# State-space unit 0 of a four-layer kernel: its first products and decays beside the last expert outputs, the closing of those outputs behind the first scans

## The diff under test

In unit 0 the closing of the second half's expert outputs moves behind the first scans. On ACT the first `apply_close` goes from state 0 to state 2 and the second from state 4 to state 5, and the copies of the four gate pieces go from states 0-3 to states 1-4. On DVE the first statistics go from before the loop to behind scan 0, the second from state 1 to state 2, and the clearing of the decays' first column is split in two. POOL starts the products once the first half's outputs are out (`e_ev` at 4), makes six of them (HFREE = 12*512 // (4*256) = 6), and only then does `ln_rstd`, `ln_shift`, waits for the last outputs and adds the residual; the second `ln_rstd` and `ln_shift` follow product 6 in place of product 2.

```diff
--- before.py
+++ after.py
@@ -982,6 +982,7 @@
             CONV = {10: 0, 11: 1, 12: 2, 13: 3}
             TAP = {11: 0, 12: 1, 13: 2, 14: 3}
             TAPPED = [g for g in range(NU) if g != 1]
+            HFREE = NJ * CH // (NDI * MC)
             SOFT, SILU, INJ, DIRECT = 8, 15, 13, 13
             NPART = 2 * PARTS - 3
 
@@ -1414,14 +1415,13 @@
 
                     for e in range(NDI):
                         conv(0, e)
+                    dve.wait_ge(h_made, NS)
+                    V.memset(decay(0)[:, :, first(0):first(0) + 1], 0.0).then_inc(zeroed, 1)
                     for e in range(NDI):
                         conv(1, e)
                     dve.wait_ge(pre_ev, len([p for p in FIRST if p in PLACE]))
                     dve.wait_ge(conv_done, 2 * NDI)
-                    for i in range(2):
-                        V.memset(decay(i)[:, :, first(0):first(0) + 1], 0.0).then_inc(zeroed, 1)
-                    dve.wait_ge(zeroed, 2)
-                    ln_stats(dve, ecs, ytok, 1, 3, e_ev)
+                    V.memset(decay(1)[:, :, first(0):first(0) + 1], 0.0).then_inc(zeroed, 1)
                     for g in range(NU):
                         d, c = UNITS[g]
                         turn = g + 1 < NU and UNITS[g + 1][0] != d
@@ -1441,7 +1441,9 @@
                                 conv(g + 2, CONV[n])
                             if m == CLOSE_UNIT * DS + min(CLOSE_DVE):
                                 dve.wait_ge(out_ev, g)
-                            if m == 1:
+                            if m == 0:
+                                ln_stats(dve, ecs, ytok, 1, 3, e_ev)
+                            if m == 2:
                                 dve.wait_ge(e_added, NT)
                                 ln_stats(dve, ecs, xt, 1, 4)
                             for name in CLOSE_DVE.get(m - CLOSE_UNIT * DS, ()):
@@ -1836,8 +1838,8 @@
                         nc.scalar.activation(z, z, ACT.Silu).then_inc(silu_z, 1)
 
                     def ahead(g, n):
-                        if n in Z_ACT:
-                            pre([(Z, g, Z_ACT[n])])
+                        if n - (g == 0) in Z_ACT:
+                            pre([(Z, g, Z_ACT[n - (g == 0)])])
                         if g == 0 and n in XE_ACT:
                             k, pair = XE_ACT[n]
                             act.wait_ge(xe_mm, sorted(XE_ACT).index(n) + 1)
@@ -1902,9 +1904,9 @@
                                 act.wait_ge(zeroed, 2 * (g // NMC) + n + 1)
                             if m >= 2:
                                 act.wait_ge(scanned, m - 1)
-                            if m == 0:
+                            if m == 2:
                                 apply_close(ytok, 1, 3)
-                            if m == 4:
+                            if m == 5:
                                 apply_close(xt, 1, 4)
                             for e in range(NDI):
                                 nc.scalar.activation(decay(m)[:, e, rest(d)], dl[g % 2][:, e, rest(d)], ACT.Exp,
@@ -2063,9 +2065,7 @@
                     ln_rstd(pool, ecs, 0, 2)
                     part_c(0)
                     step_inputs(0)
-                    ln_rstd(pool, ecs, 1, 3)
-                    ln_shift(1, 3)
-                    pool.wait_ge(e_ev, NT)
+                    pool.wait_ge(e_ev, CT)
                     for g in range(NU):
                         d = UNITS[g][0]
                         pool.wait_ge(du_done, g + 1)
@@ -2073,6 +2073,11 @@
                             m = g * DS + n
                             j = batches(g - 1) + n // NB
                             pool.wait_ge(bc_b[j % 2], 16 * (j // 2 + 1))
+                            if m == HFREE:
+                                ln_rstd(pool, ecs, 1, 3)
+                                ln_shift(1, 3)
+                                pool.wait_ge(e_ev, NT)
+                                add_residual(pool, ecs, 1, 3)
                             if g % NMC and n % (DS // 2) == 0:
                                 carry_in(g, n)
                             if m - DS in NTH:
@@ -2086,9 +2091,7 @@
                                 some = slice(n + 1 - NB, n + 1)
                                 x = hall[:, some, :, first(d)]
                                 nc.gpsimd.tensor_tensor(x, x, inj[g % 2][:, some, :], ALU.add).then_inc(injected, 1)
-                            if m == 1:
-                                add_residual(pool, ecs, 1, 3)
-                            if m == 2:
+                            if m == HFREE:
                                 ln_rstd(pool, ecs, 1, 4)
                                 ln_shift(1, 4)
                             if m - CLOSE_UNIT * DS in CLOSE_POOL:
```

## What the kernel has to compute

```python
x = x + layernorm(attention(layernorm(x)))
x = x + layernorm(experts(layernorm(x)))          # its last outputs, their closing
x = x + layernorm(block(layernorm(x)))            # state-space, below
x = x + layernorm(bitlinear(layernorm(x)))

def _mamba(x, ...):                               # 512 inner channels, 16 states
    xi, z = split(x @ in_w.T)
    u = silu(conv4(xi) + conv_b)
    dt, Bm, Cm = split(u @ xproj_w.T)
    delta = softplus(dt @ dt_w.T + dt_b)
    dA = exp(delta * A)                           # decays
    dBu = delta * Bm * u                          # products
    h = a * h + b                                 # scan over time, for each state
    y = sum_n(h * Cm) + u * Dp
    return y * silu(z) @ out_w.T
```

## Baseline

| | |
|---|---|
| median time, 3 runs | 6634.8 us (6627.84 to 6636.96) |
| profiled execution, its own time | 6625.42 us |
| profiled span | 6623.6 us |
| PE busy (matmul) | 5575.1 us, 84% |
| DVE busy | 5277.5 us, 80% |
| POOL busy | 4311.5 us, 65% |
| ACT busy | 3180.0 us, 48% |
| scans on DVE (L1373) | x1024, 2315.6 us busy, 91.4 us idle before them, 58.8 of it on the decays (L1910) |
| products on POOL (L2082) | x1024, 2381.4 us busy, 23.0 us idle before them |

### Profiler output for the unedited kernel

How to read it: one execution, slowest core, us unless ns; L and a number is a source line. 1 busy time by engine, 2 the same in 40 slices (tenths; PEclk the granted TensorE clock), 3 DMA queues, 4 the chain that set the end, 5 groups by cost and what they waited for, 6 DMA issues and landing times. The chain is left out here.

```text
span 6623.6 us, 57737 instructions
## 1 busy us (share of the span) xinstructions
PE 5575.1 (84%) x17964; PEld 3176.4 (48%) x17964; DVE 5277.5 (80%) x5936; ACT 3180.0 (48%) x6694; POOL 4311.5 (65%) x2638
## 2 busy tenths in 40 slices
PE   5788898787988879888789887898878888888887
PEld 3444455443644436444365444554445544454444
DVE  5579975799758997499974999659987599865995
ACT  1156631576316762166522675227742377424673
POOL 3269861699617886188761996629965399644984
PEclk8899999999999999999999999999999999999998
DMA  2101111111111111011120111101111011110110
GB/s 79 46 33 48 39 36 51 36 49 48 25 49 42 46 52 45 29 42 46 51 56 13 45 49 51 55 10 49 46 49 54 14 52 45 43 47 20 49 49 29
DMA packets 252055, 284.57 MB, mean 43 GB/s; under 512 B 144954, under 2 KB 209378, under 8 KB 245860
## 3 DMA queue, kind: packets, MB, share of 16 engines
q1 hardware_dynamic: 251748, 280.88, 13.2%
HBM read 259.76 MB, written 21.07 MB: 42 GB/s over the span
## 5 line engine op out<-in xcount | busy, mean ns | idle before, releaser
L2082 POOL TENSOR_TENSOR wk<-wk 128x1024 f32<-128x1024 f32 x1024 | 2381.4, 2360 | 23.0 <-DVE wk L1383 14.2
L1373 DVE TENSOR_TENSOR_SCAN wk<-ps,wk 128x1024 f32<-128x1024 f32 x1024 | 2315.6, 2281 | 91.4 <-ACT ps L1910 58.8
L1594 PE MATMUL ps<-wk,ident 128*128 128x512 f32 x4096 | 2029.5, 623 | 24.1 <-DVE wk L1393 24.1
L1910 ACT ACTIVATE ps<-wk,Aneg 128x255 f32<-128x255 f32 x4096 | 1702.0, 462 | 702.3 <-DVE wk L1373 690.9
L1594 PEld LDWEIGHTS ps<-wk,ident 128*128 128x128 f32 x4096 | 750.6, 200 | 653.4 <-issue 612.7
L1383 DVE TENSOR_TENSOR wk<-wk,ps 128x1024 f32<-128x1024 f32 x800 | 959.7, 1200 | 11.0 <-issue 10.9
L438 POOL TENSOR_SCALAR rstd<-mv 128x4 f32<-128x4 f32 x128 | 30.6, 239 | 1056.6 <-DVE mv L430 1055.5
L1589 PE MATMUL ps<-wk,sel 112*128 112x256 bf16 x800 | 230.6, 288 | 497.1 <-DVE wk L1383 488.9
L1537 PE MATMUL ps<-xnp,inT 128*128 128x256 f32 (+1 forms) x2048 | 559.6, 399 | 85.1 <-ACT wk L1780 62.7
L542 POOL TENSOR_TENSOR wk<-wk 128x4096 f32<-128x4096 f32 x64 | 530.7, 8294 | 59.9 <-ACT wk L693 59.9
L1537 PEld LDWEIGHTS ps<-xnp,inT 128*128 128x128 f32 x2048 | 395.5, 198 | 329.9 <-issue 117.2
(11 more groups left out here) (192 smaller groups left out, 7361.9 us busy)
## 6 DMA issues: line engine op xcount, KB each, us to landing
wk<-bc_scr SPq DMA_DIRECT2D x312, 512.0 KB, 3.6
wk<-in_wgT SPq DMA_DIRECT2D x8, 1536.0 KB, 7.7
wk<-in_wuT SPq DMA_DIRECT2D x8, 1536.0 KB, 10.8
wk<-in_wdn SPq DMA_DIRECT2D x8, 1536.0 KB, 6.9
wk<-in_x SPq DMA_DIRECT2D x16, 512.0 KB, 8.1
wk<-in_x SPq DMA_DIRECT2D x8, 1024.0 KB, 5.7
o_scr<-wk SPq DMA_DIRECT2D x64, 128.0 KB, 3.0
wk<-o_scr SPq DMA_DIRECT2D x32, 256.0 KB, 3.5
```

The source lines that it names most:

```text
L1373: V.tensor_tensor_scan(h, in_time(d, flat(decay(m))), h, 0.0, ALU.mult, ALU.add).then_inc(scanned, 1)
L1594: mm = nc.tensor.matmul(bank(j), ident[:], h[:, 2 * j:2 * j + 2, :] .rearrange("p e t -> p (e t)"), start=first, stop=last)
L1910: nc.scalar.activation(decay(m)[:, e, rest(d)], dl[g % 2][:, e, rest(d)], ACT.Exp, scale=Aneg[:, d, e, n:n + 1]).then_inc(dA_done, 1)
L2082: nc.gpsimd.tensor_tensor(hb[n], du[g % 2], col(Bb[j % 2][:, n % NB, :]) .broadcast_to([P, NDI, MC]), ALU.mult).then_inc(dbu, 1)
```

## On the chip

Change in run time: +0.35%.

The changed kernel takes 6654.98 us (median of 7 runs, 6636.99 to 6672.53), the kernel before in the same runs 6628.91 us. The ratio is 1.0035, 95% interval 1.0021 to 1.005: slower by 26 us, of which the interval allows 14 to 33. The profiled execution took 6658.77 us, with a span of 6656.8 us, 33.2 us more than the span before.

A forecast was written before the change was run, and what follows sets the result against it. The prediction took DVE to set the pace at the border: scan 3 1.1 us later, perhaps 0.2 more by knock-on, times eight sequences, about +10 us. It forecast 6644 us, range 6626 to 6660.

The forecast's parts named there:

- Scan 0 earlier by 5.0 us: At the border, the table load follows the output's end at 398.69, not 403.68; scan 0 starts 5.0 us earlier, about 401.8.
- Statistics, shift and apply behind scan 0, scan 2 at about 411.6: Behind scan 0: statistics to apply 3.9 us, apply 2.1, state 2's decays 1.7; scan 2 comes 2.2 us before its old place.
- The late C row: TensorE's C row for weighing state 1 ends at about 416.7, against 414.35 before; scan 3 starts 1.1 us later.
- What counts is by how much scan 3 moves, times eight: DVE paces the border, so scan 3's shift times eight sequences gives the whole change: 8 x 1.1 to 1.3, about +10 us.
- The strongest way to the other side: If the C row isn't late, scan 3 starts at 416.7, 1.7 us earlier; kernel about 6621 us; no chance of its own given.

## Review

### Why the prediction had the right side and too small a size

The forecast was about 10 us more than the kernel before, by a term at one place, and gave the largest chance (0.48) to a time within 0.2%. What came is 26 us more. That 6654.98 us still lies in the stated range (6626 to 6660) is luck: no term of the forecast stood for the larger part of the loss.

**The main cause.** The change made the kernel 26 us slower (ratio 1.0035, 1.0021 to 1.005). About 9 us of it are the border's own, 1.15 us in each of eight sequences. The larger part, about 17 us by the medians and 24 of the 33 us between the two profiled executions, arose in stretches whose instructions the change leaves alone: shifted in time, TensorE's work meets the half clock (1.2 GHz) at other places, and there DVE waits for it or TensorE itself sets the pace. Adding 1.2 us of idle DVE work to each sequence of the kernel before, and nothing of the change, cost 28 us (17 to 37) for 9.5 us of work. With the products left out for which DVE waits at such a fall, the scans behind the border, 9.7 us apart in the two kernels, came within 0.9 us. The whole kernels then were 2.4 us apart and not 26, in part because the stretches outside the scans happened to fall the other way.

**Scan 0 earlier by 5.0 us: right.** It starts at 401.62 in place of 406.77, and 0.2 of that is the sequence's own earlier start.

**Statistics, shift and apply behind scan 0, scan 2 at about 411.6: right.** The apply starts 3.88 us after the statistics (403.82 and 407.70; forecast 3.9), scan 2 at 411.44.

**The late C row: right, and shown.** The row of C for weighing state 1 stands in TensorE's queue behind the gate pieces, whose copies now stand behind the apply on ACT. It was forecast to end at 416.7 and ended at 416.52; weighing 1 waited 2.89 us for it, and scan 3 came 1.17 us later than before (forecast 1.1). With the gate pieces copied at their old states, the row's end moved up by 2.5 us and scan 3 came 1.35 us sooner than in the kernel before. The lesson of the term: when ACT copies set when TensorE could go on, and that held a row that DVE wanted, although DVE's wait ahead of scan 0 had become shorter (5.21 us in place of 7.34).

**What counts is by how much scan 3 moves, times eight: this step failed.** It takes everything behind scan 3 as a constant length, and what the clock does to it at nothing; that part measured about 17 us. The trace before seemed to bear it out: its eight sequences are alike to 0.4 us (454.4 to 454.8 us from scan 3 to the last scan's end). But that sameness belonged to when the work fell and not to the work. By their scan 0, sequences start every 808.7 to 809.2 us before, and each met the clock alike; in the changed kernel they start 805.7 to 816.6 us apart, and the same stretch takes 450.9 to 457.3 us. The seven runs of the changed kernel lie 36 us apart. Those of the kernel before lie 10 us apart beside them, but 27 us in a later set of 19, so its pattern too isn't the same in every execution. The trace before held the sign of it: of the units (16 states each, timed from scan 3 to scan 3 of the next), units 2 and 3 took 57.9 and 58.5 us at a granted clock of 0.94 and unit 4 took 56.3 at 1.00, with nearly the same DVE work (55.8 to 56.2 us). The forecast didn't look at it.

**How a fall costs time.** In the changed kernel's first sequence, unit 4, DVE's timeline shows

```profile
667.70 1.19 DVE L1384 TENSOR_TENSOR wk<-wk,ps 128x1024 f32<-128x1024 f32 x1
670.40 0.69 DVE L1400 TENSOR_TENSOR ytok<-ps,pb 128x512 f32<-128x512 f32 x1 [1.50 <-PE ps L1566]
```

and the same hand-over in the kernel before

```profile
665.50 1.20 DVE L1383 TENSOR_TENSOR wk<-wk,ps 128x1024 f32<-128x1024 f32 x1
666.61 0.69 DVE L1399 TENSOR_TENSOR ytok<-ps,pb 128x512 f32<-128x512 f32 x1
```

L1400 (L1399 before) takes up the output of the unit before; L1566 are the products that carry the block's input into that output, eight of the 156 matmul records of a unit, and only forward units have them. At half clock they end 1.5 us after DVE is ready; at full clock, in the same unit before, DVE doesn't wait. So a unit behind a forward one takes 57.9 us or 56.3 (unit 3, with a little more DVE work, 58.5 or 56.8), and one behind a backward unit 56.3 at either clock. With those products left out, the units behind a forward one took 56.3 to 57.2 us in both kernels, 56.3 at 0.94 in units that had taken 57.9. In the profile, long units (57.8 us or more) rose from 16 to 21 of the 32 behind a forward one: 5 x 1.6 = 8 of the 9.7 us that the scans lost.

**The stretch between the last scan and the next border** is paced by TensorE, busy 90% of it. It is the dearer part of the loss in the profile (11 us, and 3.3 at the end). The changed kernel, ahead of its second and of its fifth sequence, the same 1088 matmuls:

```profile
875.98:1217.49 341.51, 312.15 (x1088) 196.02 (x1086) 199.03 (x363) 82.20 (x159) 138.09 (x82) 0.95 0.12 35
3315.86:3653.62 337.76, 307.68 (x1088) 192.63 (x1086) 198.97 (x362) 82.32 (x159) 138.03 (x82) 0.96 0.12 35
```

The first takes 3.75 us more than the second, with 4.5 us more of TensorE's busy time, at the lower clock. This part is read from the traces; no run took the falls away there.

**The strongest way to the other side** (about 6621 us if the C row isn't late) was not borne out either: with that row nearly on time the kernel took 6636.75 us, 10 us more than before, where scan 3 and the small wait that remained would have made it about 8.5 us less. The rest, 19 us, arose behind the border again: in the profile 6.6 us from scan 3 to the last scans beyond that wait, 8.2 between them and the next border, 3.3 at the end.

**What stays open.** Where the falls come in a given execution can't be forecast from these traces, so neither can what a change of a few us is worth in this kernel. Every shift that was tried cost more than its own part: the change 17 us more, the change with the gate pieces at their old states 19, the pad of 1.2 us 19, the pad three times as long 6, the change with a pad of 2.4 us on top 17. So the kernel before seems to lie near the favourable end: its stretch between scans and border took 342.7 to 342.9 us each time, with the short pad 341.7 to 346.5. Why it lies there isn't shown.

### What to carry to other kernels

Where eight repeats of the same work have the same length to some tenths of a us, look whether they also have the same clock pattern; if units of equal work differ with the granted clock, a shift of one us is worth more or less than itself, and a local gain under half a per cent should be judged by the stretch that it changes and by a run with a plain pad of the same length. Find the wait through which a low clock reaches the pacing engine, and give that hand-over slack: here leaving out eight of a forward unit's 156 matmul records was worth 19 us in the kernel before and about 40 in the changed one, though not all of it comes from that hand-over, since the work is shifted again. And follow an engine's queue order through a shared buffer before moving its work: a copy moved behind an apply held back, by way of TensorE, a row that a third engine needed.

### What the runs showed of the hardware

TensorE's clock fell or didn't fall after the same activity. Around the boundary of unit 4 in the first sequence, the 8 us ahead of the place of the fall, and the 7 us from there on; before:

```profile
646.14:654.14 8.00, 5.69 (x20) 2.96 (x18) 8.00 (x5) 5.66 (x16) 8.00 (x4) 1.00 0.23 71
654.14:661.14 7.00, 5.65 (x21) 3.64 (x21) 7.00 (x6) 5.73 (x15) 5.53 (x3) 1.00 0.06 14
```

and in the changed kernel, 2.2 us later:

```profile
648.34:656.34 8.00, 5.69 (x20) 2.96 (x18) 8.00 (x5) 5.66 (x16) 8.00 (x4) 1.00 0.23 70
656.34:663.34 7.00, 6.21 (x11) 3.22 (x12) 7.00 (x6) 5.81 (x15) 5.56 (x3) 0.53 0.05 16
```

TensorE was busy 5.69 of 8 us with 20 matmuls in both; then it was granted 2.4 GHz in one and, at 0.53, almost only 1.2 GHz in the other. In those 7 us it got through 21 matmuls or 11. The two traces are alike for longer than the windows show: over the 30 us ahead, TensorE's 81 matmuls start at the same distances to 0.01 us.

The Trainium skill, on the page "TensorE: Matmul & The Clock Gate", section "What's actually happening", says that the activity monitor's window runs freely and doesn't start anew with a kernel. The traces fit a window that runs on by itself: the same 5.69 us of work in 8 was followed by 1.00 in one and 0.53 in the other. That it doesn't start anew with a kernel, no run here shows.
